# A four-layer graph network on one core: Gram matrices from a symmetric W^T W, and rebuilt chains between the stages

## What was changed

**Gram matrices.** With S = W^T W, formed once in the start phase, z z^T is h S h^T. S is symmetric, so it is kept as U + U^T, where U is the upper triangle with half the diagonal. `project_hi` forms U h_hi (20 matmuls instead of 32), `project_lo` S h_lo (16, as before), and `gram` the product of that with h_hi alone (16 instead of 24). The result is one half; ACT copies it to SBUF (`copy_gram`), and PE adds its transpose on top in PSUM (`symmetrise`, 4 flips for each of l and g). The start phase forms S for four weights (`prepare` with `product`, and `mirror`), where it transposed W before.

**Chains.** The row of squared norms is added in PSUM by four flips in `norm_rows`, so `sq_row` and the addition L997 go, and `gauss` reads PSUM; `norm_squares` becomes two smaller `spread`. ACT takes the clamped rows of the softmax straight from PSUM (`softmax_row`), the second tile of each normalisation (`normalise` with a `shift` that DVE forms), and the scaling of the Gauss part (`mix_gauss`). `layer2` gets the bias by two matmuls; its statistics are read from PSUM, and `add_bias2` goes. `split_x2` scales by the inverse deviation and leaves out the shift. In layer 1 the residual adds x + bm (`shift_x` on ACT) and the maximum with -bm in one step. `split_x` and `add_att` move from POOL to DVE; POOL keeps only the powers.

**Order.** In the slots `project` is split into `project_hi` and `project_lo`; `adj_x` stands behind 20 matmuls instead of 36; `gram` of both kinds comes before `layer2`; the values' product is split into head and tail; DVE's and ACT's lists are rewritten to match.

```diff
-            def project(s, j, l, kind, e):
...
+            def project_hi(s, j, l, kind, es):
...
+                for e in es:
+                    cols = slice(e * P, (e + 1) * P)
+                    for d in range(e + 1):
...
+                        top = diag_hi(wl, d) if d == e else wh[:, d, cols]
+                        mm(project_bank(s, kind, e), top, HTH[s][:, d, :], start=(d == 0 and e % 2 == 0), stop=False)
+                        mm(project_bank(s, kind, e), wl[:, d, cols], HTH[s][:, d, :], start=False, stop=False)
...
+                        for n in range(NT):
+                            last = mm(halves(bank)[:, n, :], y[:, e, n * P:(n + 1) * P], HTH[s][:, e, :],
...
+            def symmetrise(s, j, l, kind):
+                pe.wait_ge(gram_copied[s], j * 4 + (2 * l + kind + 1))
...
+                        last = mm(bank[:, n, m * P:(m + 1) * P], half[:, m, n * P:(n + 1) * P], ident[:],
+                                  is_transpose=True, start=False, stop=(n == NT - 1 and m == NT - 1),
+                                  skip_group_check=True)
...
+                for m in range(NT):
+                    mm(psum[s][:, 2 + m, :], ones_mm[0:2, :], bias2_mm[0:2, :], start=True, stop=False)
...
             def seam_slot(s, js, l, r, jr, jn):
...
-                for e in range(3):
-                    project(s, js, l, 0, e)
+                project_hi(s, js, l, 0, (0, 1, 2, 3))
...
                     adj_x(r, jn)
-                project(s, js, l, 0, 3)
-                project(s, js, l, 1, 0)
+                project_lo(s, js, l, 0, (0, 1))
+                project_lo(s, js, l, 0, (2, 3))
...
+                gram(s, js, l, 1, (1,))
+                symmetrise(s, js, l, 0)
+                values_head(s, l, 0)
+                symmetrise(s, js, l, 1)
+                values_tail(s, l, 0)
+                values_head(s, l, 1)
+                values_tail(s, l, 1)
...
+                if row == 1:
+                    act.wait_ge(kt_done[s], j * 2)
...
+                run(M[s][:, 1 - row, :], psum[s][:, 2, :], ACT.Relu, scale=sign,
+                    bias=(qmax, minus_qmax)[row][s][:]).then_inc(rows_ready[s], 1)
...
+                for n in ((0, 1) if layer == 3 else (1,)):
...
+                    run((CUR if layer else X)[s][:, n, :], src, ACT.Identity, scale=scale[s][:, n:n + 1],
+                        bias=bias[s][:, n:n + 1]).then_inc((cur0_ready, cur1_ready)[n][s], 1)
...
+                run(M[s][:, (1, 3)[kind], :], psum[s][:, (3, 1)[kind], :]).then_inc(gram_copied[s], 1)
...
+            def norm_shift(s, j, layer):
...
+                stt(bias[s][:], mv[s][:, :, 0], -1.0, scale[s][:], ALU.mult, ALU.mult).then_inc(shift_ready[s], 1)
...
-                nc.gpsimd.tensor_tensor(XL[s], X[s], plain(XH[s]), ALU.subtract).then_inc(xl_ready[s], 1)
...
-                    nc.gpsimd.tensor_tensor(ATT[s][0], ATT[s][0], ATT[s][t], ALU.add).then_inc(att_sum[s], 1)
```

More of the change, by code:

```diff
@@ new lines, in project_lo @@
+            def project_lo(s, j, l, kind, es):
+                wh = w_hi[l]["lg"[kind]]
+                for e in es:
+                    cols = slice(e * P, (e + 1) * P)
+                    for d in range(FT):
+                        if kind == 0 and e == 0 and d % 2 == 0:
+                            pe.wait_ge(htl_ready[s], j * 4 + (2 * l + d // 2 + 1))
+                        last = mm(project_bank(s, kind, e), wh[:, d, cols], HTL[s][:, d, :], start=False,
+                                  stop=(e % 2 == 1 and d == FT - 1))
+                last.then_inc(z_done[s], 1)
@@ L438, in gram @@
-                for i, (a, b) in enumerate(hi + lo):
-                    if n == 0 and i == len(hi):
-                        pe.wait_ge(zl_ready[s], j * 8 + (4 * l + 2 * kind + 2))
-                    last = mm(psum[s][:, (3, 1)[kind], n * nodes:(n + 1) * nodes], a, b,
-                              start=(i == 0), stop=(i == 3 * FT - 1))
-                if n == NT - 1:
-                    last.then_inc(gram_done[s], 1)
-            def values(s, j, l, n):
+                bank = psum[s][:, (3, 1)[kind], :]
@@ new lines, in gram @@
+                for y in [(ZH, ZL)[h][s][kind] for h in part]:
+                    for e in range(FT):
+                        if y is ZL[s][kind] and e == 2:
+                            pe.wait_ge(zl_ready[s], j * 8 + (4 * l + 2 * kind + 2))
+                        for n in range(NT):
+                            last = mm(halves(bank)[:, n, :], y[:, e, n * P:(n + 1) * P], HTH[s][:, e, :],
+                                      start=(y is ZH[s][kind] and e == 0 and n == 0),
+                                      stop=(y is ZL[s][kind] and e == FT - 1 and n == NT - 1))
@@ new lines, in norm_stats @@
+            def norm_stats(s, j, layer, tiles=range(NT)):
+                for n in tiles:
+                    if layer == 2:
+                        dve.wait_ge(l2_done[s], j * 2 + (n + 1))
+                        src = psum[s][:, 2 + n, :]
+                    else:
+                        dve.wait_ge(res_ready[s], j * 6 + ((0, 1, None, 2)[layer] * 2 + n + 1))
+                        src = (CUR if layer else X)[s][:, n, :]
+                    nc.vector.bn_stats(stats[s][:, n, :], src).then_inc(stats_ready[s], 1)
```

612 lines of the change are left out of this document (366 added, 246 removed).

## The computation

```python
def _L0(x, wq, wk, wm, bm):               # wm is adj
    q, k = einsum('c,bcn->bn', wq, x), einsum('c,bcn->bn', wk, x)
    scores = q[:, None, :] + k[:, :, None]
    att = softmax(where(scores > 0, scores, 0.01 * scores), axis=-1)
    agg = einsum('bcn,bmn->bcm', x, att)
    return relu(einsum('oc,bcm->bom', wm, agg) + bm[None, :, None])
def _L1(h, causal_mask, W_lang, W_grav, W_V, W_O, gate_logit, log_sigma):   # also _L3
    z_l, z_g, v = (einsum('bnd,ed->bne', h, W) for W in (W_lang, W_grav, W_V))
    zn = z_l / maximum(norm(z_l), EPS)
    A_l = maximum(einsum('bnd,bmd->bnm', zn, zn), 0.0) * not_eye
    d2 = maximum(sq + swapaxes(sq) - 2.0 * einsum('bnd,bmd->bnm', z_g, z_g), 0.0)
    A_g = exp(-d2 / (2.0 * sigma * sigma)) * not_eye
    K = w_l * row_stochastic(A_l * mask) + (1.0 - w_l) * row_stochastic(A_g * mask)
    return einsum('bnd,ed->bne', einsum('bnm,bmd->bnd', K, v), W_O)
def _L2(x, support, kernel, bias):         # both are adj
    return einsum('bnf,nm->bmf', x, support * kernel) + bias
x = layernorm(x + _L0(...)); x = layernorm(x + _L1(...))
x = layernorm(x + _L2(...)); x = layernorm(x + _L3(...))
```

## The kernel as it stood

| | us |
|---|---|
| median of 3 runs (2262.24 to 2265.63) | 2265.52 |
| the profiled execution | 2265.96 |
| its span in the trace | 2264.2 |
| PE busy in the span | 2230.2 (98%) |
| DVE busy | 1814.6 (80%) |
| ACT busy | 811.3 (36%) |
| POOL busy | 376.7 (17%) |

### Its profile

One profiled execution on the slowest core, in us unless ns is written; L12 is line 12 of the kernel. 1 busy time (PEld: TensorE's weight loads), 2 busy tenths in 40 slices (PEclk: granted clock), 3 DMA queues, 4 the chain that ended last, 5 costly groups with the idle time before them and its releaser, 6 DMA issues.

```text
span 2264.2 us, 37798 instructions
## 1 busy us (share of the span) xinstructions
PE 2230.2 (98%) x15204; PEld 2046.7 (90%) x15204; DVE 1814.6 (80%) x4601; ACT 811.3 (36%) x1513; POOL 376.7 (17%) x326
## 2 busy tenths in 40 slices
PE   7999999999999999999999999999999999999997
PEld 5899999989999899999989999899999999999896
DVE  7678788787887878878787887878888787887875
ACT  5424234242433424333242333424334242342421
POOL 1102121120211202112120211202112021211200
PEclk9999999999999999999999999999999999999998
DMA  5000000000000100000000000100001000000000
GB/s 177 19 1 11 29 10 29 1 29 10 10 29 1 38 1 10 29 10 29 1 10 29 10 29 1 38 1 10 29 1 38 1 11 29 10 29 1 20 1 19
DMA packets 23664, 44.89 MB, mean 20 GB/s; under 512 B 2625, under 2 KB 2881, under 8 KB 23489
## 3 DMA queue, kind: packets, MB, share of 16 engines
q1 hardware_dynamic: 23488, 42.48, 5.6%
HBM read 25.70 MB, written 16.78 MB: 19 GB/s over the span
## 4 chain that ended last, share of the span: by engine, by line
PE 84%; DVE 12%; issue 3%; ACT 1%; DMA 0%; POOL 0%; SPq 0%; POOLq 0%; DVEq 0%; ACTq 0%
PE psum L303 20%; PE psum L441 14%; PE psum L307 10%; PE psum L425 10%; PE psum L419 10%; PE psum L420 9%; PE psum L311 6%; DVE zs L809 5%; DVE full L917 2%; PE psum L375 2%; DVE stats L865 2%; PE psum L371 1%; PE psum L384 1%; ACT vs L592 1%; DVE full L1031 1%
## 5 line engine op out<-in xcount | busy, mean ns | idle before, releaser
L441 PE MATMUL psum<-zs 128*128 128x256 f32 x3072 | 398.6, 285 | 0.0
L441 PEld LDWEIGHTS psum<-zs 128*128 128x128 f32 x3072 | 382.8, 192 | 4.9
L592 ACT ACTIVATE zs<-psum 128x512 fp32r<-128x512 f32 (+1 forms) x456 | 238.7, 532 | 397.0 <-PE psum L425 305.6
L1203 POOL TENSOR_TENSOR rstd<-veps,minus_half 128x2 f32<-128x2 f32 x128 | 102.2, 798 | 1207.9 <-DVE veps L874 1207.9
L809 DVE TENSOR_TENSOR zs<-psum,zs 128x512 fp32r<-128x512 f32 (+1 forms) x456 | 266.9, 610 | 23.5 <-ACT zs L592 21.7
L592 ACT ACTIVATE vs<-psum 128x512 fp32r<-128x512 f32 x128 | 76.5, 598 | 553.8 <-PE psum L307 553.8
L1199 POOL TENSOR_TENSOR full<-full 128x512 f32<-128x512 f32 x96 | 145.5, 1516 | 442.3 <-DVE zs L809 433.8
L311 PE MATMUL psum<-ident,full 128*128 128x128 f32 x1412 | 191.6, 276 | 19.1 <-DVE full L1022 5.2
L311 PEld LDWEIGHTS psum<-ident,full 128*128 128x128 f32 x1412 | 165.0, 142 | 34.6 <-DVE full L1022 5.5
L865 DVE BATCH_NORM_STATS2 stats<-full 128x6 f32<-128x512 f32 x256 | 163.5, 681 | 0.0
L1031 DVE SCALAR_TENSOR_TENSOR full<-psum,rdeg,full 128x512 f32<-128x512 f32 x128 | 96.0, 750 | 82.6 <-PE psum L307 82.6
(11 more groups left out here) (139 smaller groups left out, 5097.1 us busy)
## 6 DMA issues: line engine op xcount, KB each, us to landing
full<-in_x_dram SPq DMA_DIRECT2D x32, 512.0 KB, 4.1
out_dram<-full SPq DMA_DIRECT2D x32, 512.0 KB, 2.9
full<-in_L_gnn_W_lang_dram SPq DMA_DIRECT2D x2, 1024.0 KB, 6.2
full<-in_L_gnn_W_V_dram SPq DMA_DIRECT2D x2, 1024.0 KB, 7.1
full<-in_L_gnn_W_O_dram SPq DMA_DIRECT2D x2, 1024.0 KB, 6.6
full<-in_L_gnn_W_grav_dram SPq DMA_DIRECT2D x2, 1024.0 KB, 5.7
full<-in_adj_dram SPq DMA_DIRECT2D x1, 256.0 KB, 2.6
bias_row<-in_L_gnn_bias_dram SPq DMA_DIRECT2D x1, 256.0 KB, 6.9
```

The lines of the kernel that those rows point to most:

```text
L441: last = mm(psum[s][:, (3, 1)[kind], n * nodes:(n + 1) * nodes], a, b, start=(i == 0), stop=(i == 3 * FT - 1))
L592: return nc.scalar.activation(dst, src, func, **kw)
```

## Measured

Run time went down by 5.7%.

The changed kernel takes 2136.51 us (median, 2135.43 to 2137.12), the kernel before 2265.08 in the same runs: a ratio of 0.943 (95% interval 0.942 to 0.945), 129 us less. The forecast was 2090, range 2030 to 2140. So the direction and that range held, but a gain of 176 us was forecast, and the time lies outside the forecast case's own range, 2055 to 2118.

What follows compares the result with a forecast made beforehand. PE's own work was taken to set the time. Fifteen turns falling from 137.1 to 124.5 gave -189, first slot, last three and closing chain -14, start +27: -176 on 2265.96, so 2090 us, range 2030 to 2140.

Steps and rivals of the forecast that it cites:

- the slower clock: Rival: short PE waits in seam slots make PE's granted clock fall to 1.2 GHz, 2117 to 2144 us; chance 0.13.
- Matmuls, -14.3: PE, all slots of a turn: matmuls removed, less added flips and two bias matmuls (0.45 us a middle slot), net -14.3 us.
- Gone short waits, -1.0: Short PE waits at the slots' starts vanish, as lo parts are needed 20 matmuls later: -1.0 us a turn.
- POOL, -1.4: Seam slots: without POOL's additions, DVE's attention subtractions run undisturbed and the aggregate's wait of about 0.7 us goes: -1.4 a turn.
- The first aggregate, 0.25: Seam slot: the first aggregate waits 0.25 us for layer 4's residual on DVE, behind two attention steps.
- `adj_x`, 2.1: Seam slots: adj_x waits for DVE's kernel_rows, 0.4 us in the first and 1.7 in the second, 2.1 a turn.
- `mix_values` without a wait: Seam slot: ACT's rounding of the transposed kernel matrix takes 2.5 us, PE's cover is 2.64, so no wait, 0.1 to spare.
- End of the seam slot and `norm_rows`, 1.3; middle slots, 0.2: New PE waits a turn: seam slot ends 0.8 us, norm_rows of the next slot 0.5, normalisation after layer 3 0.2.
- Start, +27: Start phase: products S, mirror flips and roundings, less the flips of W, add 27 us, between 15 and 45.
- the 2021 to 2050 of that rival: Rival: PE stays full as the waits are covered, 2021 us, up to 2050 with some waits left; chance 0.14.
- Flips and DVE's bound: Two rivals: adding flips cost 0.276 us each, 2226 us, chance 0.04; DVE's path bounds the seam slot, slower, chance 0.03.
- POOL's powers: Rival: one small POOL power on the chain in each of 64 slots takes 0.44 us longer, 2118 us; chance 0.05.

Runs made afterwards that it cites:

- the two POOL runs: Changed kernel with the three row additions of each batch back on POOL: behind the attention subtractions 2181.54 us, the last two allowed beside them 2177.57 us.
- The combined kernel: Changed kernel with bias matmuls over 128 rows, adj_x waiting for kernel_rows only where it must, first attention tiles over the values' lo part: 2079.92 us.

## Afterwards

### Why the prediction was right in kind and 46 us short

The time is above the forecast case's own range. It lies within 2030 to 2140, by 3.5 us, only because that range left room for the slower clock (2117 to 2144), which did not come: that part is luck. By the prediction's own steps, for a turn, where 2.6 us of the gain failed to come:

- *What bounds.* Right. PE's work sets the time, and every edit that took work or a wait from PE came off the end.
- *Matmuls, -14.3.* The 160 removed matmuls and the flips came nearly as counted. The adding flips aren't dear. Four take 0.36 us and the first matmul behind them 0.20 instead of 0.12, that is 0.11 each, not 0.099 (+0.4 a turn):

```profile
442.94 0.60 PE L538 MATMUL psum<-ident,full 128*128 128x128 f32 x4
443.30 0.36 PE L468 MATMUL psum<-xs,w1l_lo 128*128 128x256 f32 x1
443.50 0.28 PE L469 MATMUL psum<-xs,w1l_lo 128*128 128x256 f32 x1
```

  The step that failed is the bias: "only two rows of weights, but the same 512 columns", 0.45. It was 0.86 by the run without it, of which the two rows are 0.37: +0.8 a turn, 12 us.
- *Gone short waits, -1.0.* Failed whole: +1.0, 15 us. I took 30.38 + 29.98 - 2 x 29.7 for waits, but they were steps slightly longer than the ones read, and they stayed. With -3.36 for the matmuls and 0.4 for the bias the two middle slots, 30.3 and 30.0 before, come to 27.3 and 27.0; they are 27.36 and 27.28, without a wait by the trace.
- *POOL, -1.4.* Right. The collision was real and is gone: 690 ns instead of 1203 for the attention subtractions, and the two POOL runs show what it was worth to move the additions. The wait that it caused stood in the second pair of aggregates, first before and then after:

```profile
462.84 1.09 PE L371 MATMUL psum<-vs,zs 128*128 128x512 f32 x4
463.99 0.73 PE L375 MATMUL psum<-zs 128*128 128x512 f32 x2
...
465.05 1.09 PE L419 MATMUL psum<-vs,zs 128*128 128x512 f32 x4
465.98 0.62 PE L423 MATMUL psum<-zs 128*128 128x512 f32 x2
```

  Four matmuls took 1.15 us there and now take 0.93; with the steps behind them it is 0.68 us a seam slot, all gone. The first pair did not wait before; its wait is new:
- *The first aggregate, 0.25.* Failed in cause and size: 0.81 in each seam slot by the bracket, 1.04 by the steps, +1.6 a turn, 24 us. I followed DVE's residual, but not the buffer: the old order had matmuls of `project` between `mix_values` and the aggregate, the new one has none, and the rounding must wait until `mix_values` has read the tile beneath.
- *`adj_x`, 2.1.* Right in place and cause, and nearly in size (1.83 by the brackets, 2.3 by the steps, +0.2).
- *`mix_values` without a wait.* Right; but the count of its cover should have gone on to the step behind it.
- *End of the seam slot and `norm_rows`, 1.3; middle slots, 0.2.* Hardly there: the weight loads ahead of the closing transposes waited 7.7 us in all, in 32 slots, PE itself not at all. -1.5, 22 us in the other direction, which hid part of the misses above.
- These come to +2.5 of the 2.6.
- *Start, +27.* With the first slot's gain taken off, PE's work in it grew by 20.8 us, nearly as counted (25.6 - 3.8 = 21.8), but its idle time grew too, from 17.8 to 25.3, where I had let the roundings hide in it. Inside the bounds given; +5. It was read from the trace alone.

The rivals: PE did not stay full. The combined kernel has it all but full by its busy time and still takes 2080, so the 2021 to 2050 of that rival were priced too low too, by the same steps and the start; some 1.5 us a turn of its steps are still waits. The clock stayed at 1.00 in all four slots, in spite of the idle 1.36 us in every second seam slot, so no level of 1.2 GHz there. Flips and DVE's bound fell. A flip in `symmetrise` steps by 0.109 us to the next, which is over the 0.1 named as a sign of being wrong, but so does every flip of the kernel before: 0.099 was the mean of a run that ends in a shorter step, and adding costs nothing. POOL's powers did not collide: 690 ns on average over all three kinds of them, though many stood beside DVE steps with two SBUF inputs. Of the groups by form, the first of POOL's three, then DVE's and POOL's timelines at one such place:

```profile
L1402 POOL TENSOR_TENSOR rstd<-veps,minus_half 128x2 f32<-128x2 f32 x96 | 66.3, 690 | 952.1 <-DVE veps L1053 952.1
...
470.57 0.30 DVE L1159 CUSTOM_DVE_ANT_0 full<-full,ident 128x128 f32<-128x128 f32 x1
470.53 0.69 POOL L1402 TENSOR_TENSOR last_rstd<-veps,minus_half 128x2 f32<-128x2 f32 x1 [32.49 <-DVE veps L1053]
```

The Trainium skill ("SBUF — State Buffer", Who interferes with whom) has it that a DVE instruction with two SBUF inputs contends with a GpSimd instruction that reads SBUF. The additions on POOL agree (1185 against 691 ns). The powers show none of it: of 192, 63 overlap a diagonal (L1159) and 32 overlap `split_x2` (L1232), both with two SBUF inputs, and they take 689 to 691 ns, like those with nothing beside them (690); the diagonals take 0.29 us there and 0.28 elsewhere. So the prediction's step from that rule to a power that the diagonals hold up each time did not come true.

### What to carry to other kernels

When work is taken off the engine that bounds, follow each operand of what now stands next to each other down to its buffer: a tile written over one that the step ahead still reads is a wait, whatever the producers' queues say. Count a difference between a slot and the sum of its steps as a wait only if the trace names a releaser for it, and then count the wait in steps: the idle time in the trace was 0.2 us short of the cost each time here. A wait placed at the head of a group for one of its members, and a matmul of an odd shape, are cheap to look for and were worth 26 and 14 us here.

### What was not expected of the hardware

A weight load of two rows between loads of 128 did not run beside the matmul ahead, and neither did the load behind it: 0.17 and 0.37 us idle, 0.37 us a slot in the sum, all gone with 128 rows, 126 of them zero, and the same 512 columns. An addition of 128x512 with both inputs in SBUF takes 1.44 us on POOL on average (1.27 to 1.74 in the stretch that I read) and 0.69 on DVE.
